# Grouped attention: softmax sums turned to tokens, inverted there and spread back by small matmuls

### What does this kernel compute?

```python
def _gqa_forward(hidden_state, encoder_hidden_state, encoder_attention_mask, Wq, bq, Wk, bk, Wv, bv, Wo, bo, gamma, beta):
    ...
    scores = jnp.einsum('bkgld,bksd->bkgls', q, k) * scale
    scores = scores + encoder_attention_mask[:, :, None, :, :]
    attn = jax.nn.softmax(scores, axis=-1)
    out = jnp.einsum('bkgls,bksd->bkgld', attn, v)
    out = out.transpose(0, 3, 1, 2, 4).reshape(b, l, H)
    out = out @ Wo + bo
    x = out + hidden_state
    ...                                   # layer norm of x
```

### What does the change do?

Before, one matmul with a 128 x 128 selection matrix copies each head's sum over its 32 rows for all 512 tokens, and DVE inverts that 128 x 512 tile and multiplies. After, four small matmuls, one for each 128 tokens, take `raw` as weights and 4 columns of the selection matrix as the moving side; the result is 128 tokens x 16 sums (4 token tiles x 4 heads). DVE inverts those 16 columns. Sixteen small matmuls, one for each token tile and head, take one column of the inverse, repeated 32 times, as weights and the identity as the moving side, and write it over 32 rows x 128 tokens; DVE multiplies `raw` by that bank directly. The two steps stand in key tiles 3 and 5 of the next group instead of at its end. Each takes a bank of the ring.

```diff
-    inv = sb("inv", [P, T])
+    inv = sb("inv", [P, QT, G2])
...
+    SUM_AT, SPREAD_AT = 3, 5
...
-        def normalize(b, g, base):
+        def weight_sums(b, g, base):
 
             pe.wait_ge(raw_done, b * KV2 + g + 1)
-            nc.tensor.matmul(take(base)[:], weight_sum[:], raw[g % 2][:], start=True, stop=True).then_inc(dve_full, 1)
+            bank = take(base)
+            for qt in range(QT):
+                mm = nc.tensor.matmul(bank[:, qt * G2:(qt + 1) * G2], raw[g % 2][:, qt * P:(qt + 1) * P],
+                                      weight_sum[:, 0:P:32],
+                                      start=True, stop=True, skip_group_check=True)
+            mm.then_inc(dve_full, 1)
+
+        def spread(b, g, base):
+
+            pe.wait_ge(inv_done, b * KV2 + g + 1)
+            bank = take(base)
+            for qt in range(QT):
+                for h in range(G2):
+                    mm = nc.tensor.matmul(bank[32 * h:32 * h + 32, qt * P:(qt + 1) * P],
+                                          inv[:, qt, h:h + 1].broadcast_to([P, 32]), ident[:], start=True, stop=True,
+                                          skip_group_check=True)
+            mm.then_inc(dve_full, 1)
...
@@ PE, main
+                if g > 0 or not first:
+                    if kt == SUM_AT:
+                        weight_sums(*before(b, g), base)
+                    if kt == SPREAD_AT:
+                        spread(*before(b, g), base)
 
             if nx:
                 turn(*nx, base)
-            if g > 0 or not first:
-                normalize(*before(b, g), base)
...
@@ DVE
+        def invert(b, g, base):
+            wait(dve, att_done, b * KV2 + g)
+            nc.vector.reciprocal(inv[:].rearrange("p q h -> p (q h)"), full(base)[:, 0:QT * G2]).then_inc(dve_free, 1)
+            freed(base)
+            dve.sem_inc(inv_done, 1)
+
         def normalize(b, g, base):
-            wait(dve, att_done, b * KV2 + g)
-            nc.vector.reciprocal(inv[:], full(base)[:]).then_inc(dve_free, 1)
+            nc.vector.tensor_tensor(att[g % 4][:], raw[g % 2][:], full(base)[:], ALU.mult).then_inc(dve_free, 1)
             freed(base)
-            nc.vector.tensor_tensor(att[g % 4][:], raw[g % 2][:], inv[:], ALU.mult).then_inc(att_done, 1)
+            dve.sem_inc(att_done, 1)
```

More of the change, by code:

```diff
@@ L1680, in grouped_attention @@
     v_done, combined, mask_used = (sem(n) for n in ("v_done", "combined", "mask_used"))
-    pv_done, raw_done, att_done, added = (sem(n) for n in ("pv_done", "raw_done", "att_done", "added"))
+    pv_done, raw_done, inv_done, att_done, added = (
+        sem(n) for n in ("pv_done", "raw_done", "inv_done", "att_done", "added"))
     passed = sem("passed")
@@ L1694, in grouped_attention @@
     EARLY = KV2 - 2
-    FIRST = (2 + 2 + MAXES + 1) + START * (MAXES + 1) + 2 + (START - 1) + 2
-    PER = KV2 * (1 + MAXES + 1) + 2 + 2 + KV2 // 2 * (1 + FT) + 2
+    SUM_AT, SPREAD_AT = 3, 5
+    FIRST = (2 + 2 + MAXES + 1) + START * (MAXES + 1) + 2 + 2 * (START - 1) + 2
+    PER = KV2 * (2 + MAXES + 1) + 2 + 2 + KV2 // 2 * (1 + FT) + 2
     def group(b, g):
@@ L2036, in whole @@
             weigh(B - 1, KV2 - 1, KT - 1)
-            normalize(B - 1, KV2 - 1, base)
+            weight_sums(B - 1, KV2 - 1, base)
+            spread(B - 1, KV2 - 1, base)
             project(B - 1, KV2 - 3, base)
@@ L2186, in main @@
                         layer_var(b - 1, base)
+                if g > 0 or not first:
+                    if kt == SUM_AT:
+                        invert(*before(b, g), base)
+                    if kt == SPREAD_AT:
+                        normalize(*before(b, g), base)
             if nx:
@@ L2218, in whole @@
             base = FIRST + (B - 1) * PER
+            invert(B - 1, KV2 - 1, base)
             normalize(B - 1, KV2 - 1, base)
```

### Where does the old version spend its time?

The page is one execution under the profiler, slowest core; times in us unless marked ns, Lnnn a source line. Parts: engine busy times, 40 slices in busy tenths (PEclk is TensorE's granted clock), DMA queues, the critical chain, the costliest instruction groups (busy, mean ns, idle before and its releaser), DMA issues. The chain is left out here.

```text
span 5243.6 us, 50935 instructions
## 1 busy us (share of the span) xinstructions
PE 4545.6 (87%) x14498; PEld 1603.0 (31%) x14498; DVE 3437.7 (66%) x4134; ACT 1455.5 (28%) x2072; POOL 1764.7 (34%) x1057
## 2 busy tenths in 40 slices
PE   6999988799978888897886998989986898988879
PEld 2333333244422222221332232323322222222224
DVE  5666666111048888888335877778774888888943
ACT  1333233211012121222212544444451222221212
POOL 2566566200034646464010000101001564646511
PEclk8999999899989999999897999999998999999989
DMA  3111111100010000000022131312101000000000
GB/s 118 52 41 47 46 47 31 82 20 28 0 75 19 15 14 15 14 14 14 25 78 37 38 66 36 69 36 57 22 10 72 15 14 22 14 14 14 14 33 24
DMA packets 75668, 184.22 MB, mean 35 GB/s; under 512 B 13328, under 2 KB 46864, under 8 KB 70416
## 3 DMA queue, kind: packets, MB, share of 16 engines
q1 hardware_dynamic: 71376, 156.00, 10.2%
q0 software_dynamic: 4032, 25.17, 1.3%
HBM read 140.76 MB, written 39.85 MB: 34 GB/s over the span
## 5 line engine op out<-in xcount | busy, mean ns | idle before, releaser
L2118 DVE TENSOR_REDUCE gq_mx<-gq_dve_bank 128x1 f32<-128x512 f32 x1024 | 639.8, 685 | 157.5 <-PE gq_dve_bank L1918 150.6
L2273 ACT ACTIVATE gq_probs<-gq_score 128x1024 f32<-128x1024 f32 x512 | 497.8, 1023 | 547.8 <-PE gq_score L1936 536.8
L658 POOL TENSOR_TENSOR L1tm_rs<-L1tm_r,L1tm_states 128x512 f32<-128x512 f32 x256 | 389.2, 1526 | 408.4 <-PE L1tm_out_bank L261 212.2
L658 POOL TENSOR_TENSOR L3tm_rs<-L3tm_r,L3tm_states 128x512 f32<-128x512 f32 x256 | 388.5, 1523 | 408.7 <-PE L3tm_out_bank L261 213.3
L1434 POOL TENSOR_TENSOR at_total<-at_total,at_probs 128x1024 f32<-128x1024 f32 x192 | 449.6, 2376 | 75.6 <-ACT at_probs L1394 75.6
L1394 ACT ACTIVATE at_probs<-at_score 128x1024 f32<-128x1024 f32 x256 | 251.0, 1023 | 595.7 <-PE at_score L1106 547.6
L1918 PE MATMUL gq_dve_bank<-gq_k_st,gq_q_st 96*128 96x512 bf16 x1024 | 364.9, 395 | 51.4 <-DMA gq_q_st<-q_parts 26.2
L393 DVE TENSOR_TENSOR_SCAN L1tm_states<-L1tm_w,L1tm_states,L1tm_kv 128x512 f32<-128x512 f32 x256 | 389.0, 1520 | 5.5 <-ACT L1tm_states L538 4.2
L393 DVE TENSOR_TENSOR_SCAN L3tm_states<-L3tm_w,L3tm_states,L3tm_kv 128x512 f32<-128x512 f32 x256 | 388.9, 1520 | 5.5 <-ACT L3tm_states L538 4.2
L1275 DVE TENSOR_REDUCE at_mx<-at_dve_bank 128x1 f32<-128x512 f32 x512 | 317.1, 685 | 53.1 <-PE at_dve_bank L1089 51.1
L1936 PE MATMUL gq_score<-gq_q_st,gq_k_st 99*128 99x512 bf16 x1024 | 312.9, 388 | 37.0 <-DMA gq_q_st<-gq_m_part 19.7
(11 more groups left out here) (355 smaller groups left out, 7017.6 us busy)
## 6 DMA issues: line engine op xcount, KB each, us to landing
at_k_st<-k_parts SPq DMA_DIRECT2D x48, 256.0 KB, 4.4
gq_q_st<-q_parts SPq DMA_DIRECT2D x96, 128.0 KB, 4.9
at_ctxT<-context SPq DMA_DIRECT2D x4, 2048.0 KB, 7.2
k_parts<-at_k_part SPq DMA_DIRECT2D x16, 512.0 KB, 2.6
ml_mask_b<-L_mask SPq DMA_DIRECT2D x4, 2048.0 KB, 7.2
L1tm_v_st<-v_parts SPq DMA_DIRECT2D x16, 512.0 KB, 3.4
gq_ctxT<-context POOLq DMA_DIRECT2D x4, 2048.0 KB, 11.3
gq_mask<-L_mask POOLq DMA_DIRECT2D x16, 512.0 KB, 8.9
```

The costliest lines, as they stand in the source:

```text
L658: nc.gpsimd.tensor_tensor(rs[j % 2][:], r[:, ft % 2], states[j % 4][:, 0:T], ALU.mult).then_inc(rs_done, 1)
L2118: nc.vector.tensor_reduce(mx[:, h, qt, half:half + 1], full(base)[:], AX_X, ALU.max).then_inc(dve_free, 1)
L2273: nc.scalar.activation(probs[i % 4][:], score[unit][:], ACT.Exp).then_inc(score_free, 1)
```

### How long did it take before?

| | |
|---|---|
| time, median of 3 runs | 5245.58 us (5244.69 to 5249.55) |
| span of the profiled execution | 5243.6 us |
| PE busy over the span | 4545.6 us (87%) |
| PEld busy | 1603.0 us (31%) |
| DVE busy | 3437.7 us (66%) |
| ACT busy | 1455.5 us (28%) |
| POOL busy | 1764.7 us (34%) |
| mean granted PE clock | 0.940 |
| first and last reciprocal of the softmax sums | 2878.0 and 3938.6 us |

### Did it help?

Slower: a run takes 0.57% more time than it did.

The changed kernel takes 5273.98 us (median of 4 runs, 5273.11 to 5277.54); the kernel before, timed beside it, 5247.4 us (median of 4). The ratio is 1.0057, with a 95% interval of 1.0042 to 1.0071: slower by about 30 us. The profiled execution of after is the slowest of its four, with a span of 5275.9 us against 5243.6 us.

The account below looks back on a forecast made before the run. PE was taken as the limit inside a group, at 2.83 us a key tile. Added 2.3 x 32 = 74 us, less 38 us back (21, 12 and 5), gave +36 us: 5281 us, range 5252 to 5335 us.

Parts of the forecast that it names:

- DVE's reciprocal was mostly hidden: At the group's end, outside the key tiles, DVE's long reciprocal only partly holds PE up; inside a group PE is the limit.
- The sums were priced at 0.8 us: On PE in the key tiles, four fp32 products for the sums add 0.8 us, at most 0.9, 32 times.
- The spreading was priced at 1.5 us: On PE in the key tiles, sixteen spreading products add 1.5 us, between 1.07 and 3.7 us, 32 times.
- What came back at the group's ends: At 15 ends with a projection, removing the 1.13 us sum matmul and 0.28 us wait returns 21 us; other ends nothing.
- The layer norm was to give back 12 us: After three groups PE stalled 5.28 us on DVE's layer norm; DVE comes free 4 us earlier, 12 us in all.
- Another 5 us: The last group and longer time for the key DMAs may give 5 us.
- the sign: Whole kernel: slower at chance 0.78, faster 0.14, same 0.08.
- the forecast of 36 us more: Whole kernel: 74 us added on PE less 38 us given back, +36 us, so 5281 us.
- The forecast for the other side: Small matmuls overlap so well that both steps cost 1.0 us a group, 32 us; about 5237 us; faster had chance 0.14.

### Why was the prediction right in sign and size, though three of its terms were off?

**The main cause.** The kernel became slower because the twenty small products run on PE in the stretch where PE sets the pace, the key tiles of the next group: they lengthen these by 1.92 us a group, 0.8 for the four sums and 1.1 for the sixteen spreading products, or 61 us if all 32 groups are counted alike. Of the two steps, 0.81 and 1.01 us pass from the products' start to PE's next instruction. With one product left in each step, and all hand-overs between PE and DVE kept, the lengthening fell to 0.62 us and the kernel took 5242.2 us, 0.9993 of the time before (0.9983 to 1.0003).

**That DVE's reciprocal was mostly hidden** behind PE's work and a DMA was the first step, and it held. With the reciprocal of the old kernel cut from 128 x 512 to 128 x 16, and all else left in place, the time fell by about 6 us, to 0.9989 (0.998 to 0.9999), although DVE had 3.09 us less to do in each of 32 groups.

**The sums were priced at 0.8 us** by products with the same weight loads but 128 columns, 0.23 us each as an upper bound. The trace shows 0.81 us from the first of them to the next scores (3406.64 to 3407.45). Eight instructions (each fp32 product is two) in 0.81 us are 0.10 us each with only 4 columns to stream; the value products with 128 columns take 0.115 us an instruction, so it is hardly the columns that cost. The Trainium skill, "TensorE: Matmul & The Clock Gate", section "LDWEIGHTS (loading the stationary operand)", puts the time of a weight load at its columns divided by 1.2 GHz, 107 ns for 128 columns; 8 x 107 ns gives an estimate of 0.85 us, and the trace agrees with its 0.81 us. The single product with 512 columns that they replace took 0.96 us to the next instruction (3406.47 to 3407.43 in the kernel before), so turning the product round saved 0.15 us of PE and no more.

**The spreading was priced at 1.5 us**, between 1.07 us (all four column groups at once) and 3.7 us (one after the other). It took 1.08 us and lengthened its key tile by 1.1 us: the lower end. This term was too high by 0.4 us a group, 12 us in all. The Trainium skill, "TensorEngine Tiling (Array Packing)", section "Key Properties", states that tiles operate independently, and that different ones can load weights and multiply in parallel; the trace agrees: the sixteen products fit into 1.08 us, where sixteen at the 0.23 us of a value product in the full array would be 3.7 us.

**What came back at the group's ends** was forecast as 21 us at ends with a projection (at each 1.13 us of sum product and 0.28 us of PE's wait for the reciprocal) and nothing at the others, because there the DMA of the maxima sets the next start. Both held. From the turn of the maxima to the next scores, eleven of the 14 ends with a projection fell from about 8.7 to 7.29 us, the three before a new batch by 1.5 to 2.3 us, 21 us in all (the forecast had counted 15 such ends; the last stands behind the last group). The sum of 1.41 us an end was right, its parts were not: with only the reciprocal cut short such an end fell by 0.54 us and not by the 0.28 us of wait that the row shows, and taking out the sum product gave the other 0.86 us and not 1.13. At the ends with queries the old kernel showed no wait before the scores, as PE's own work ended about when the DMA landed; the changed kernel takes the same 4.89 us there and shows PE waiting 0.87 us for that DMA, at the place of the old sum product.

**The layer norm was to give back 12 us**, 4 us at each of three groups, since DVE comes free 4 us earlier. This step failed. Over the three groups that end with it and the key tiles behind them, the change gained about 1 us against the ordinary lengthening. The timeline of DVE in the changed kernel shows why:

```profile
3231.64 0.75 DVE L2127 TENSOR_SCALAR gq_qf<-gq_dve_bank,gq_vec 128x512 f32<-128x512 f32 x1 [2.23 <-PE gq_dve_bank L1908]
3232.53 3.35 DVE L2194 RECIPROCAL gq_std<-gq_std 128x512 f32<-128x512 f32 x1
```

The freed DVE meets the product of the next queries, which is not ready, and waits 2.23 us for PE before it can go on to the layer norm. That begins 4.95 us after the turn (3227.58) instead of 6.64 us (3218.72 to 3225.36 in the kernel before), 1.7 us earlier and not 4. In the old kernel with the reciprocal alone cut short it was the same: DVE waited 2.27 us for the queries, and the layer norm began 5.89 us after the turn, 0.75 us earlier. And PE still stalls there, on DVE and then on ACT, whose exponentials come behind the layer norm's last step:

```profile
3240.27 0.39 PE L1921 MATMUL gq_dve_bank<-gq_k_st,gq_q_st 96*128 96x512 bf16 x1 [1.62 <-DVE gq_mx L2141]
3246.74 1.04 PE L1939 MATMUL gq_score<-gq_q_st,gq_k_st 99*128 99x512 bf16 x2 [6.08 <-ACT gq_probs L2305]
```

**Another 5 us** were to come from the last group and from more time for the DMA of the keys. They did not come. From ACT's copy of the last group's output to the layer mean 20.3 us pass in both kernels. The ends before a new batch gave together 1.4 us more than three other ends with a projection, but behind two of them the key tiles grew by 3.6 us instead of 1.9. The reason stands in the granted clock: 0.94 over these key tiles in the changed kernel, 1.00 in the kernel before. The first weighing of one of them, after and before:

```profile
3356.29 1.92 PE L1954 MATMUL gq_out_bank<-gq_probs,gq_v_st 128*32 128x512 f32 x8
...
3345.50 1.06 PE L1951 MATMUL gq_out_bank<-gq_probs,gq_v_st 128*32 128x512 f32 x8
```

One group with a layer norm had a granted clock of 0.91 in its key tiles against 1.00 before, and its key tiles grew by 3.9 us, those of the other two by 2.4. By these differences the lower clock cost the three groups about 5 us of the profile. What brought it down there was not tried.

So the sign rests on a mechanism that the runs show, but that the forecast of 36 us more came so near, inside the 22 to 37 us of the measured interval, was in part luck, because two misses cancelled: the added work was 61 us and not 74, and what came back, less what the clock cost, was about 23 us and not 38 (the stage grew by 37.9 us in the profile). The forecast for the other side, in which both steps cost 1.0 us, fell short by half: the two steps take 1.9 us.

**What stays open.** Moving both steps to the group's end, where PE waits for the DMA anyway, halved their cost at an end with queries while the clock was full (1.0 instead of 1.9 us), but that kernel took 1.0121 of the time before (5304.07 us). In its profiled execution the clock fell at eleven ends, which cost about 22 us. What brings the clock down there was not settled, nor what made other executions of it up to 20 us longer than the profiled one.

### What carries over to other kernels?

Before work is moved from a slow instruction on one engine to many small ones on another, ask which engine paces the very stretch where they land: 3.1 us off DVE at a place where it was hidden bought 0.2 us a group (6 us over 32), and 1.9 us on PE at a place where PE ran without gaps cost 1.9 us. Where an engine is freed earlier, look at what it needs next; here DVE's 4 us shrank to 1.7 because its next input came from the same PE. And several small products in a row cost here by their number, each with 128 columns of weights to load, and hardly by the columns that they stream: turning round a product of 512 columns into four of 4 columns with 128 x 128 weights saved 0.15 us of 0.96.

### What did the runs show of the hardware that was not expected?

With both steps at the group's end, the granted clock fell in ends that had it at 1.00 in the changed kernel: sixteen instructions of the projection took 8.81 us at a granted mean of 0.84 over the stretch, and 7.11 us at 1.00. The levels are 1.2 and 2.4 GHz; a mean of 0.84 says that part of the stretch ran at the lower. The work was the same in both; about 22 us went this way in the profiled execution, as much as the move was to save, and the kernel was the slowest of those tried.

Four column groups with fp32 products of 128 columns overlapped almost fully: sixteen products in 1.08 us, where 0.23 us each in the full array would be 3.7 us.
